# A transformer layer with experts on both sides of attention: the experts taken by pairs of batches, attention's entry moved into the first experts' last units, and the second block's first search moved into attention's last groups

## The chip, the cores and the metric

One core of a Trainium2 chip. The metric is the device time of one execution in microseconds. The kernel computes in fp32; where matmuls carry much weight, each fp32 operand is split into a high and a low part (`_hi`, `_lo`) and three products are summed.

## The reference

Input x is 4 batches of 1024 rows of 256. The layer is experts, attention, experts:

```python
x = x + 0.5 * ffn(layernorm(x), gate_w, w1, w2)
x = x + attn(layernorm(x), W1, b1, Wp, bp)     # 16 heads of 16, causal
x = x + 0.5 * ffn(layernorm(x), gate_w, w1, w2)

def ffn(x, gate_w, w1, w2):                    # 8 experts, hidden 1024
    probs = softmax(einsum('BTC,CE->BTE', x, gate_w))
    top_p, top_idx = top_k(transpose(probs, (0, 2, 1)), 256)   # 256 rows for each batch and expert
    xin = take_along_axis(x[:, None], top_idx[..., None], axis=2)
    y = einsum('BElH,EHC->BElC', gelu(einsum('BElC,ECH->BElH', xin, w1)), w2)
    return zeros.at[b_idx, top_idx].add(y * top_p[..., None])
```

## The kernel before

The program is four blocks, one after the other, each with a barrier of all engines at its end: `norm_block` (layer norm, gate scores and their softmax for all batches; a table of normalized rows and probabilities goes to DRAM), `experts_block` (block 1, adds into `x1`), `attention_block`, and `experts_block` again (block 2, adds into the output).

**Experts.** A unit is one expert for one pair of batches: 512 rows, so there are 16 units in a block (8 experts, 2 pairs). POOL gathers a unit's rows by indirect DMA from the table (L771), PE turns them (L806, `turn_rows`), ACT and DVE split them (`xs_hi` L881, `xs_lo` L932). The unit then has 8 steps j. In each, PE forms 128 hidden columns (`multiply_up`, L820, 6 matmuls of 512 columns), ACT applies Gelu twice (`act_f` L912, `h_hi` L914), DVE takes the low part (`h_lo` L954), and some steps later PE multiplies by w2 (`multiply_down`, L837, 12 matmuls of 256). The list `DOWNS` places these: none at step 2, two at step 6, one at each other step. At step 1 of the next unit DVE scales the result out of PSUM (`scale`, `y` L964), and POOL adds it to DRAM by indirect DMA (L782). At steps 5 and 6 PE turns the next unit's rows, in two halves through one PSUM bank, so the second half waits until DVE has drained the first.

**Weights.** An expert's w1 and w2 (1 MB each) are loaded by SP (L740, L743) and split in 16 pieces by ACT (`w_hi` L890) and DVE (`w_lo` L948). A block has 9 loads (`LOADS`: expert 0 to 7, and 0 again): most experts serve both pairs in two successive units, so that their 16 pieces spread over two units, one at each step. `PIECES` sets the steps; a load for a single unit between gives two pieces at each step.

**The search.** For each pair of batches, the threshold that leaves 256 rows for each expert is found in 15 rounds (`DIGITS`) of two bits. In a round DVE makes three masks (`tries` L475), PE counts them (`route_count`, L562, 8 matmuls of 48 columns), and DVE derives the next digit (`kept` L499, `add` L506, `trial`, `tries`, `thr`, `base`). Then `route_ties` and `route_rank` on PE with `route_fill` and `route_place` on DVE give each row its place, and each unit gets its list of rows: 16 masks on DVE (`hot`, L597), 16 small matmuls on PE (L612), and `index` (L622). The first pair's search and the first 3 lists (`EARLY_LIST`) run at the start of a block, before any unit. The second pair's 15 rounds run in units 0 and 1, one at each step (`ROUNDS`), for its rows are first wanted in unit 3.

**Attention.** Work is written out as lists of steps (`HEAD`, `LOOP`, `END`) which every engine walks. 4 groups of 4 heads for each batch; a group has 12 steps of scores (L1491), exponentials (ACT L1557) and weighing with the values (L1507), and next to them the maxima of the next group (PE L1474, DVE L1622 and L1626). `HEAD` loads batch 0 of x1, loads and splits the weights, normalizes, sets the stacks `sq` and `sk` (POOL, L1385 and L1386) and the values `val` (DVE, L1584), and turns the rows (L1440). `END` walks batch 3 without a next batch, and closes with the projection, the gate and the table for block 2. A queue's steps stand in the order written, on SP too.

## Time and profile before

| | us |
|---|---|
| median of 3 runs | 1832.57 |
| range of the 3 runs | 1830.31 to 1838.18 |
| the profiled execution's own time | 1835.69 |
| its span in the trace | 1833.6 |
| PE busy | 1517.8 (83%) |
| DVE busy | 1161.1 (63%) |
| ACT busy | 766.3 (42%) |
| POOL busy | 480.3 (26%) |

The span is cut in stages: the norm block (0 to 50 us), the first search (50 to 107), the units of block 1 (107 to 516), the way to attention's first matmul (516 to 557), attention (557 to 1356), the second block's first search (1356 to 1412), and the units of block 2 (1412 to 1833). Times in rows of a timeline are microseconds from the span's start. PEclk is the granted clock of TensorE, 1.0 at full speed (2.4 GHz) and 0.5 at half (1.2 GHz).

### The profile page before, as it was taken

How to read it: one execution, taken by the hardware profiler on the slowest of the kernel's cores; microseconds unless marked ns; L12 is line 12 of the kernel's file. 1: busy time of each engine (PE TensorE's matmuls, PEld its weight loads, DVE VectorE, ACT ScalarE, POOL GpSimd, SP SyncE). 2: the span in 40 equal slices, each digit the busy share in tenths (PEclk: the TensorE clock that was granted, in tenths of full speed). 3: DMA queues.
4: the chain of work that ended last, by engine and by line, in shares of the span. 5: the costliest groups of instructions: out<-in, count | busy, mean ns of one | idle time of the engine just before them, and what ended most of it. 6: DMA issues, size and time to landing. Idle time of an engine off the chain costs nothing. (4 is left out here: it accounts for less than half of the span.)

```text
span 1833.6 us, 28906 instructions
## 1 busy us (share of the span) xinstructions
PE 1517.8 (83%) x10384; PEld 1082.7 (59%) x10384; DVE 1161.1 (63%) x3582; ACT 766.3 (42%) x1380; POOL 480.3 (26%) x453
## 2 busy tenths in 40 slices
PE   3268999999923888988999889888833899999997
PEld 2157888888823434453445444543332788888886
DVE  6766465555433877778776877786366855555552
ACT  2134454454411154543554445444611534444542
POOL 2021544444331012101211121112102134444442
PEclk9579999999966698998799889986965999999998
DMA  2813343444232233432333233423022324334432
GB/s 92 278 59 82 55 96 82 93 93 91 34 68 63 61 96 80 86 77 86 83 72 75 92 78 67 86 70 66 1 93 82 81 59 87 80 78 93 93 70 24
DMA packets 87435, 146.83 MB, mean 80 GB/s; under 512 B 10816, under 2 KB 71104, under 8 KB 84160
## 3 DMA queue, kind: packets, MB, share of 16 engines
q1 hardware_dynamic: 62720, 110.91, 22.5%
q0 software_dynamic: 24576, 34.10, 11.5%
q8 instruction: 84, 1.38, 0.3%
q14 instruction: 55, 0.45, 0.1%
HBM read 98.31 MB, written 50.59 MB: 81 GB/s over the span
## 5 line engine op out<-in xcount | busy, mean ns | idle before, releaser
L1557 ACT ACTIVATE expo_a<-bankB_a 128x1024 f32<-128x1024 f32 (+3 forms) x384 | 298.9, 811 | 302.2 <-PE bankB_a L1491 299.8
L912 ACT ACTIVATE act_f<-up 128x512 f32<-128x512 f32 x256 | 153.0, 598 | 425.4 <-PE up L820 425.4
L1474 PE MATMUL bankA_a<-sk_a,sq_a 63*128 63x512 f32 (+3 forms) x768 | 252.0, 463 | 63.5 <-DVE first_top_a L1622 22.1
L837 PE MATMUL down<-w_hi,h_hi 128*128 128x256 f32 x1024 | 297.8, 291 | 0.0
L837 PE MATMUL down<-w_lo,h_hi 128*128 128x256 f32 x1024 | 290.1, 283 | 0.0
L837 PE MATMUL down<-w_hi,h_lo 128*128 128x256 f32 x1024 | 290.0, 283 | 0.0
L948 DVE TENSOR_TENSOR w_lo<-w_in,w_hi 128x256 fp32r<-128x256 f32 x288 | 121.5, 422 | 258.0 <-ACT w_hi L890 257.8
L1474 PEld LDWEIGHTS bankA_a<-sk_a,sq_a 63*128 63x128 f32 x768 | 119.7, 209 | 247.6 <-DVE first_top_a L1622 103.2
L954 DVE TENSOR_TENSOR h_lo<-act_f,h_hi 128x512 fp32r<-128x512 f32 x256 | 176.3, 689 | 84.4 <-ACT h_hi L914 84.4
L1399 POOL TENSOR_SCALAR_AFFINE_SELECT expo_a<-expo_a 128x512 f32<-128x512 f32 x128 | 81.3, 637 | 547.8 <-ACT expo_a L1557 547.8
L820 PE MATMUL up<-xs_hi,w_hi 128*128 128x512 f32 x512 | 206.3, 403 | 3.3 <-DVE xs_lo L932 3.3
L820 PE MATMUL up<-xs_lo,w_hi 128*128 128x512 f32 x512 | 204.5, 399 | 0.0
L1491 PE MATMUL bankB_a<-sq_a,sk_a 64*128 64x512 f32 (+3 forms) x768 | 197.7, 425 | 7.3 <-DMA sq_a<-ntopT_a 4.6
L820 PE MATMUL up<-xs_hi,w_lo 128*128 128x512 f32 x512 | 202.0, 395 | 0.0
L837 PEld LDWEIGHTS down<-w_lo,h_hi 128*128 128x128 f32 x1024 | 196.4, 192 | 4.9
L837 PEld LDWEIGHTS down<-w_hi,h_hi 128*128 128x128 f32 x1024 | 196.1, 192 | 5.3
L837 PEld LDWEIGHTS down<-w_hi,h_lo 128*128 128x128 f32 x1024 | 196.0, 191 | 0.0
L1507 PE MATMUL bankO_a<-expo_a,val_a 128*32 128x512 f32 (+3 forms) x1536 | 179.6, 543 | 1.2 <-POOL expo_a L1399 1.0
L1622 DVE TENSOR_REDUCE first_top_a<-bankA_a 128x1 f32<-128x512 f32 x256 | 167.2, 685 | 18.9 <-PE bankA_a L1474 16.7
L1626 DVE CUSTOM_DVE_ANT_0 bankA_a<-bankA_a,later,first_top_a 128x128 f32<-128x128 f32 (+3 forms) x256 | 132.7, 555 | 36.0 <-PE bankA_a L1474 34.9
L914 ACT ACTIVATE h_hi<-up 128x512 fp32r<-128x512 f32 x256 | 151.9, 594 | 0.0
L771 POOL DMA_INDIRECT rows<-table,slots x128 | 132.6, 1036 | 61.6 <-issue 33.4
(172 smaller groups left out, 2310.7 us busy)
## 6 DMA issues: line engine op xcount, KB each, us to landing
w_in<-in_L_ffn_w_dram SPq DMA_DIRECT2D x36, 1024.0 KB, 5.4
sq_a<-q_rows SPq DMA_DIRECT2D x32, 256.0 KB, 5.4
sk_a<-k_rows SPq DMA_DIRECT2D x32, 256.0 KB, 7.2
table<-row_n SPq DMA_DIRECT2D x4, 1056.0 KB, 8.1
table<-row_a SPq DMA_DIRECT2D x4, 1056.0 KB, 5.3
xin<-in_L_attn_x_dram SPq DMA_DIRECT2D x4, 1024.0 KB, 9.5
xin_a<-x SPq DMA_DIRECT2D x4, 1024.0 KB, 7.1
q_rows<-qk_hi_a SPq DMA_DIRECT2D x16, 256.0 KB
```

Source lines behind the costliest of these rows:

```text
L771: pool.indirect_dma_start(rows[:, u % 2, q, :], None, table, bass.IndirectOffsetOnAxis(lists[:, u % 4, q:q + 1], 0)).then_inc(gathered[u % ...
L820: last = pe.matmul(up[:, j % 2, :], w[:, slot, kc, j * P:(j + 1) * P], x[:, u % 2, kc, :], start=(k == 0), stop=(k == len(terms) - 1))
L837: last = pe.matmul(down[:, q, 0:C], h[:, k, cut], w[:, slot, j, :], start=(j == 0 and m == 0), stop=(j == J - 1 and m == len(terms) - 1))
L912: act.activation(act_f[:, j % 2, :], up[:, j % 2, :], ACT.Gelu)
L914: up_ring.emptied(act.activation(h_hi[:, k % HR, :], up[:, j % 2, :], ACT.Gelu))
L954: dve.tensor_tensor(h_lo[:, k % HR, :], act_f[:, j % 2, :], h_hi[:, k % HR, :].bitcast(F32), ALU.subtract).then_inc(h_ready, 1)
L1474: pe.matmul(bankA[:, k, 0:k1 - k0], sq[rows, g % NS, h % 2, qt * P:(qt + 1) * P], sk[rows, g % NS, h % 2, k0:k1], start=True, stop=True).t ...
L1491: last = pe.matmul(bankB[:, p, x, 0:HALF - cols(i)], sk[rows, g % NS, p, kt * P:(kt + 1) * P], sq[rows, g % NS, p, q0:(half + 1) * HALF], ...
L1507: last = pe.matmul(bankO[32 * h:32 * (h + 1), 0, cols(i):HALF], val[:, kt, v0:v0 + 32], ex[:, i % NX, h, 0:HALF - cols(i)], start=(kt == 0 ...
L1557: ringB.emptied(act.activation(ex[:, i % NX, p:G:2, 0:HALF - cols(i)], bankB[:, p, :, 0:HALF - cols(i)], ACT.Exp, scale=SCALE))
L1622: ringA.emptied(dve.tensor_reduce(before, bankA[:, k, 0:n], AX.X, ALU.max))
L1626: ringA.emptied(dve.tensor_tensor_reduce(bankA[:, k, 0:n], bankA[:, k, 0:n], c.later[:, BANK - n:BANK], 1.0, before if k0 else -3e38, ALU. ...
```

## The change

1. **Experts by pairs.** All 8 experts run for the first pair, then all 8 for the second, in falling order. A block has 15 loads in place of 9, and almost every unit brings the next expert's 16 pieces. `EARLY_LIST` 3 becomes `AHEAD` 2. The second pair's rounds stand at steps 1, 3 and 5 of units 0 to 4 (the count on PE a step earlier), `route_ties` to `route_place` in unit 5. On DVE a round now follows `h_lo` and `scale` as one piece, and all weight pieces follow it. The ring of hidden tiles shrinks from 6 to 5.
2. **Attention's entry in block 1.** A new class `Entry` owns attention's weights, biases and x1 tiles, on the SBUF of the norm block's row tiles. In block 1 SP loads the weights in unit 7 and batch 0 of x1 after the last unit of the first pair; ACT splits in unit 11, DVE in unit 12; the statistics are in unit 12, the normalization in unit 14. POOL no longer waits at the end of block 1 for the last adds to land; the load of batch 2 waits for them. The stacks and values are set in a first step `clear` of `HEAD`. `NS`, the number of stack slots, is 3 in place of 4, and the stack of group 5 is issued after the first top row of group 4.
3. **The second block's first search in attention.** `END` gets the step `open` after step 8 of group 2, then one round at the end of each step, 15 in all, `ties` and `rank` between the last weighings, `hots` and `list` for two units among the closing steps. The banks come from attention's ring `bankA` (3 banks). Block 2 then begins with the 16 `w_lo` pieces of expert 0 and the turned rows.

```diff
-    HR = 6
-    LOADS = list(range(E)) + [0]
-    SLOT = [0, 1, 0, 0, 1, 0, 1, 0, 1]
-    USES = [(0, 0), (1, 0), (2, 0), (2, 1), (1, 1)] + [(n, p) for n in range(3, E) for p in range(2)] + [(E, 1)]
+    HR = 5
+    LOADS = list(range(E)) + list(range(E - 2, -1, -1))
+    SLOT = [n % 2 for n in range(len(LOADS))]
+    USES = [(n, 0) for n in range(E)] + [(n, 1) for n in range(E - 1, len(LOADS))]
...
-    ROUNDS = {(n // J, n % J): n for n in range(DIGITS)}
-    LAST_ROUND = (DIGITS // J, DIGITS % J)
+    ROUNDS = {(n // 3, 1 + 2 * (n % 3)): n for n in range(DIGITS)}
+    COUNTS = {(u, j - 1): n for (u, j), n in ROUNDS.items()}
+    DONE = DIGITS // 3
+    TIES, FILL, RANK, PLACE = ((DONE, j) for j in range(4))
+    SPLIT, STATS, NORM = E + 3, E + 4, E + 6
...
+                if n == SECOND and entry is not None:
+                    entry_weights(entry, nc, sp)
+                if n == SECOND + 2 and entry is not None:
+                    last = max(u for u in range(U) if UNITS[u][1] == 0)
+                    sp.wait_ge(added[last % 2], dma_total(last))
+                    entry_rows(entry, sp)
...
-            for u in (U - 2, U - 1):
-                pool.wait_ge(added[u % 2], dma_total(u))
+            pool.wait_ge(added[U % 2], dma_total(U - 2))
+            if entry is None:
+                pool.wait_ge(added[(U - 1) % 2], dma_total(U - 1))
...
+            if begun is None:
                 route_open(r, dve, chain, 0)
...
+            else:
+                for w in (1, 2):
+                    for j in range(J):
+                        weight_lo(0, w, j)
...
                     hidden_lo(u, j)
                     if j == 1 and u:
                         scale(u - 1)
-                    if n is not None:
+                    if (u, j) in ROUNDS:
+                        n = ROUNDS[u, j]
+                        dve.wait_ge(r.counted, counts_before(1) + n + 1)
+                        route_kept(r, dve, chain, n, at)
+                        route_add(r, dve, chain)
                         route_next(r, dve, chain, 1, n)
...
-    NS = 4
+    NS = 3
...
-    HEAD = Segment([("load",), ("weights",), ("stats",), ("split",), ("norm",)] + X + [("ready",), ("qk", 4, 0), ("qk", 4, 1), ("spill", 4)]
+    HEAD = Segment([("clear",)] + X + [("ready",), ("qk", 4, 0), ("qk", 4, 1), ("spill", 4)]
...
+    SEARCH = {(2, 8): [("open",)], **{(2 + (9 + n) // N, (9 + n) % N): [("count", n)] for n in range(DIGITS)}}
+    END = Segment(list(once([s for g in (1, 2, 3) for s in group(g, ahead=g < 3, nxt=g < 2)], {**RESIDUAL, **SEARCH}))
+                  + [("weigh", 3, N - 2), ("ties",), ("weigh", 3, N - 1), ("sums", 3, 1), ("rank",), ("out", 3, 1)] + ATT
+                  + [("hots", 0)] + PROJ + [("list", 0), ("send",), ("gate_stats",), ("hots", 1), ("rows",)] + ROW
+                  + [("list", 1), ("gate",)], HEAD)
```

DVE in an early unit of an experts block, around a step with `scale` (names: `kept` to `base` are a round, `y` is the scaling, `w_lo` a weight piece). Before, unit 1 without `y`, a round at each step:

```order
L499 TENSOR_SCALAR kept<-spare,digit_f 128x48
L948 TENSOR_TENSOR w_lo<-w_in,w_hi 128x256
L506 TENSOR_REDUCE add<-kept 128x16
L954 TENSOR_TENSOR h_lo<-act_f,h_hi 128x512
L473 TENSOR_TENSOR trial<-base,add 128x48
L475 TENSOR_TENSOR tries<-prob,trial 128x384
L514 TENSOR_TENSOR thr<-thr,add 128x16
L481 TENSOR_TENSOR base<-thr,digit_i 128x48
L948 TENSOR_TENSOR w_lo<-w_in,w_hi 128x256
```

Of the change, unit 1, steps 1 and 2:

```order
L974 TENSOR_TENSOR h_lo<-act_f,h_hi 128x512
L984 TENSOR_SCALAR y<-down,gain 128x256 x4
L505 TENSOR_SCALAR kept<-spare,digit_f 128x48
L512 TENSOR_REDUCE add<-kept 128x16
L480 TENSOR_TENSOR trial<-base,add 128x48
L482 TENSOR_TENSOR tries<-prob,trial 128x384
L520 TENSOR_TENSOR thr<-thr,add 128x16
L488 TENSOR_TENSOR base<-thr,digit_i 128x48
L968 TENSOR_TENSOR w_lo<-w_in,w_hi 128x2x128 x2
L602 TENSOR_SCALAR hot<-slot,place 128x128 x3
L974 TENSOR_TENSOR h_lo<-act_f,h_hi 128x512
```

`kept` and `add` moved from ahead of `h_lo` to behind it, and the pieces behind the round.

PE in the last group of attention (`bankB` scores, `bankO` weighing, `spare` or `bankA` with `tries` a count). Before, three steps:

```order
L1491 MATMUL bankB_a<-sq_a,sk_a 128x512 x4
L1507 MATMUL bankO_a<-expo_a,val_a 32x256 x4
L1491 MATMUL bankB_a<-sq_a,sk_a 128x384 x4
L1507 MATMUL bankO_a<-expo_a,val_a 32x128 x4
L1491 MATMUL bankB_a<-sq_a,sk_a 128x256 x4
```

Of the change:

```order
L1607 MATMUL bankB_a<-sq_a,sk_a 128x512 x4
L1623 MATMUL bankO_a<-expo_a,val_a 32x256 x4
L567 MATMUL bankA_a<-tries,ones 128x48 x8
L1607 MATMUL bankB_a<-sq_a,sk_a 128x384 x4
L1623 MATMUL bankO_a<-expo_a,val_a 32x128 x4
L567 MATMUL bankA_a<-tries,ones 128x48 x8
L1607 MATMUL bankB_a<-sq_a,sk_a 128x256 x4
```

A count stands at the end of each step.

DVE from attention's projection to block 2. Before (`rT_lo_a` splits attention's rows, `xres_a` takes the projection, the rest is the closing normalization):

```order
L1602 TENSOR_TENSOR rT_lo_a<-bankA_a,rT_hi_a 128x512 x4
L1651 TENSOR_TENSOR xres_a<-bankA_a,xres_a 128x512 x4
L141 BN_STATS stats_a<-xres_a 128x6 x8
L145 BN_AGGR mean_var_a<-stats_a 128x2 x8
L148 TENSOR_SCALAR var_eps_a<-mean_var_a 128x8
L163 TENSOR_SCALAR row_a<-xres_a,mean_var_a,rstd_a 128x256 x8
```

Of the change:

```order
L1747 TENSOR_TENSOR rT_lo_a<-bankA_a,rT_hi_a 128x512 x4
L602 TENSOR_SCALAR hot<-slot,place 128x128 x16
L1796 TENSOR_TENSOR row_n<-bankA_a,row_n 128x2x256 x4
L626 TENSOR_TENSOR index<-bankA_a,first 128x4
L141 BN_STATS stats_a<-row_n 128x6 x8
L145 BN_AGGR mean_var_a<-stats_a 128x2 x8
L148 TENSOR_SCALAR var_eps_a<-mean_var_a 128x8
L602 TENSOR_SCALAR hot<-slot,place 128x128 x16
L163 TENSOR_SCALAR row_n<-row_n,mean_var_a,rstd_a 128x256 x8
```

Two runs of 16 `hot` masks and two `index` now stand among the closing steps.

## Rows read from the trace of the kernel before

**Rows 1.** Windows: length, busy PE PEld DVE ACT POOL (instructions), PEclk, DMA share, GB/s.
```profile
107.00:516.00 409.00, 397.06 (x2832) 351.22 (x2832) 230.62 (x688) 192.67 (x415) 157.14 (x129) 0.98 0.35 75
516.00:557.40 41.40, 0.06 (x2) 0.01 (x1) 21.95 (x36) 2.56 (x8) 21.79 (x7) 0.53 0.33 70
```
**Rows 2.** Windows: units 0 to 2 of block 1, unit 1, unit 3.
```profile
107.00:199.00 92.00, 82.61 (x665) 69.74 (x665) 61.39 (x210) 39.23 (x87) 21.96 (x18) 0.93 0.28 70
136.30:169.80 33.50, 29.95 (x290) 25.14 (x289) 25.27 (x83) 14.71 (x35) 7.25 (x4) 0.95 0.33 80
199.00:223.40 24.40, 24.40 (x170) 22.02 (x171) 11.14 (x32) 9.68 (x18) 10.62 (x9) 1.00 0.28 45
```
**Rows 3.** Timeline, DVE, search and close: start, length, instruction [idle before <- releaser].
```profile
1344.67 2.67 DVE L163 TENSOR_SCALAR row_a<-xres_a,mean_var_a,rstd_a 128x256 f32<-128x256 f32 x8 [1.77 <-POOL rstd_a L154]
...
1395.42 2.69 DVE L597 TENSOR_SCALAR hot<-slot,place 128x128 f16<-128x128 f16 x16
1398.80 0.16 DVE L622 TENSOR_TENSOR index<-spare,first 128x4 uint32<-128x4 f32 x1 [0.68 <-PE spare L612]
```
**Rows 4.** Timeline, DVE and ACT: a `scale` step, a plain step, a round.
```profile
143.31 0.68 DVE L954 TENSOR_TENSOR h_lo<-act_f,h_hi 128x512 fp32r<-128x512 f32 x1
143.91 1.65 DVE L964 TENSOR_SCALAR y<-down,gain 128x256 f32<-128x256 f32 x4
...
213.25 0.60 ACT L912 ACTIVATE act_f<-up 128x512 f32<-128x512 f32 x1 [1.74 <-PE up L820]
...
214.37 0.69 DVE L954 TENSOR_TENSOR h_lo<-act_f,h_hi 128x512 fp32r<-128x512 f32 x1 [1.80 <-ACT h_hi L914]
...
1358.43 0.27 DVE L499 TENSOR_SCALAR kept<-spare,digit_f 128x48 f32<-128x48 f32 x1 [0.48 <-PE spare L562]
...
1359.22 0.56 DVE L475 TENSOR_TENSOR tries<-prob,trial 128x384 bf16<-128x384 f32 x1
```
**Rows 5.** Timeline, PE: a count, and the second turn in units 4 and 7.
```profile
146.33 0.37 PE L562 MATMUL spare<-tries,ones 128*128 128x48 bf16 x8 [1.82 <-DVE tries L475]
...
240.95 0.66 PE L806 MATMUL turn<-ident,rows 128*128 128x128 f32 x4 [0.56 <-DVE xs_lo L932]
...
314.05 0.66 PE L806 MATMUL turn<-ident,rows 128*128 128x128 f32 x4 [0.22 <-DVE xs_lo L932]
```
**Rows 6.** Window behind the first of these waits.
```profile
147.50:150.00 2.50, 2.50 (x15) 1.79 (x14) 2.24 (x8) 0.62 (x2) 2.19 (x2) 0.50 0.62 67
```
**Rows 7.** Timeline, all engines: from block 1 to attention's first matmul.
```profile
521.94 1.55 POOL L782 DMA_INDIRECT x<-y,slots  x1 [0.30 <-issue]
...
529.83 0.37 SPq L1314 DMA_DIRECT2D xin_a<-x  x1
...
541.14 6.93 POOL L1385 MEMSET sk_a<- 128x8192 f32 x1
...
542.32 1.98 DVE L1584 MEMSET val_a<- 128x2304 f32 x1 [0.43 <-issue]
544.33 13.00 DVE L1593 TENSOR_SCALAR xin_a<-xin_a,mean_var_x,rstd_x 128x256 f32<-128x256 f32 x8
...
557.39 3.71 PE L1440 MATMUL bankA_a<-ident,xin_a 128*128 128x128 f32 x16 [41.34 <-DVE xin_a L1593]
```
**Rows 8.** Timeline, all engines: from attention's end to block 2's first unit.
```profile
1356.56 0.38 SPq L740 DMA_DIRECT2D w_in<-in_L_ffn_w_dram  x1
...
1356.65 0.07 DVE L487 MEMSET add<- 128x16 int32 x1 [0.94 <-PEq L1214]
...
1367.55 2.56 ACT L890 ACTIVATE w_hi<-w_in 128x256 fp32r<-128x256 f32 x8 [0.67 <-DMA w_in<-in_L_ffn_w_dram]
...
1412.05 0.80 PE L820 MATMUL up<-xs_hi,w_hi 128*128 128x512 f32 x1 [1.41 <-DVE xs_lo L932]
```
**Rows 9.** Window: attention's last group.
```profile
1300.00:1325.00 25.00, 21.25 (x168) 7.50 (x164) 1.37 (x5) 19.03 (x27) 5.08 (x8) 0.93 0.00 1
```
**Rows 10.** Page, costliest groups: the pieces of weights, both blocks together.
```profile
L948 DVE TENSOR_TENSOR w_lo<-w_in,w_hi 128x256 fp32r<-128x256 f32 x288 | 121.5, 422 | 258.0 <-ACT w_hi L890 257.8
```

More of the change, by code:

```diff
@@ new lines, in entry_stats, with entry_moments @@
+def entry_stats(en, dve, chain, t):
+    m = en.moments
+    if t == 0:
+        dve.wait_ge(en.x_loaded, 16)
+    ins = dve.bn_stats(m.stats[:, t, :], en.xin[:, t, :])
+    if t == en.s.TT - 1:
+        chain.did(ins)
+def entry_moments(en, dve, chain):
+    m = en.moments
+    chain.pause()
+    for t in range(en.s.TT):
+        last = dve.bn_aggr(m.mv[:, t, :], m.stats[:, t, :])
+    chain.did(last)
+    chain.settle()
+    dve.tensor_scalar(m.ve[:], m.mv[:, :, 1], LN_EPS, None, ALU.add).then_inc(m.var_ready, 1)
@@ L1030, with entry_norm @@
+def entry_norm(en, dve, t):
+    m = en.moments
+    if t == 0:
+        dve.wait_ge(m.rstd_ready, 1)
+    ins = dve.tensor_scalar(en.xin[:, t, :], en.xin[:, t, :], m.mv[:, t, 0:1], m.rstd[:, t:t + 1], ALU.subtract, ALU.mult)
+    if t == en.s.TT - 1:
+        ins.then_inc(en.an_ready, 1)
 class Segment:
-    FILLS = ("x", "qk", "v", "max", "top", "out", "att", "proj", "row", "gate")
+    FILLS = ("x", "qk", "v", "max", "top", "out", "att", "proj", "row", "gate", "count", "ties", "rank", "list")
```

457 lines of the change are left out of this document (262 added, 195 removed).

## The prediction

> **What bounds the kernel now.** I read the page's slices first, then windows by stage, the waits of PE, and the timeline around each boundary. Within a block's units PE is the bound: 397 of 409 us busy [rows 1]. Two stretches have an idle or nearly idle PE: 41.4 us between block 1 and attention's first matmul, with 0.06 us of PE work, and 55.5 us from block 2's first load to its first `up` [rows 8]. The first is a chain: the last add issued, its landing, the load of x1, statistics, the normalization of 13.00 us, the turning [rows 7]. The second is a chain too, between DVE and PE, one count at a time. A third loss is inside the blocks: units 0 to 2 take 92.0 us, unit 1 alone 33.5, where a unit without a round takes 24.4, so 18.8 us are lost there in each block [rows 2]. The change shortens both chains and rebuilds the third.
>
> **The change part by part**, against the profiled execution's 1835.7 us.
>
> *One list fewer ahead of block 1.* A list is 16 masks, 2.69 us, and 0.68 us of wait for PE with a small add [rows 3]: **-3.5**.
>
> *Attention's entry.* POOL issues its last add until 523.5 [rows 7]; it no longer waits for the landing, and a boundary costs about 0.9 us (DVE's wait at the next one is 0.94 [rows 8]). Rows, weights and normalization are ready, so PE turns at 524.4 instead of 557.39 [rows 7]: **-33.0**. The two memsets of POOL, 6.93 us each [rows 7], now start with the turning; they end near 538.5, while the stacks that need them come behind the turning, the first products and a round trip through DRAM, so they stay hidden. DVE's memset of `val`, 1.98 us, stands ahead of its first low part, which comes behind four turns on PE and a copy on ACT; at most 0.5 is lost. That memset ran inside POOL's 6.93 us and was not slowed, while the normalization beside the same memsets took 13.00 us where eight such instructions elsewhere take 2.67 [rows 3, 7]. The Trainium skill (SBUF — State Buffer, "SBUF: two separate sides") says that VectorE in a two-port mode and GpSimd take their common port pair exclusively, the later one blocked for a whole instruction; the 13.00 us agree, the 1.98 us do not. By the rule DVE's memset would wait one POOL memset of 6.93 us, and the sum below would be some 7 us smaller a gain.
>
> *Block 2's start.* No search; weights and gathers remain. The load is issued at 1356.56 and ACT ends its second half of pieces at 1370.1 [rows 8]. DVE then has the last piece, 0.42 [rows 10], and the first `xs_lo`, some 0.7, and a second turn follows: 0.9 us of PE (a quarter of 3.71 for 16 [rows 7]) and 1.41 of wait [rows 8]. That makes 1373.5; the gathers now share the DMA engines with the loads, for which I add 2 us (between 0 and 6; 11.0 us pass from the issue to the second half's first piece [rows 8], for two loads). First unit at 1375.5 instead of 1412.05 [rows 8]: **-36.5**.
>
> *The rounds in units 0 to 5.* I walk one of units 1 to 4 from its start. Unit 3's 24.4 us [rows 2] are 8 `up` and 8 `down` of PE, two turns and a list; I split them as 1.39, 1.48, 0.42 and 0.45. A count is 0.25 of the 0.37 shown [rows 5], for it overlaps. ACT starts 0.2 behind the end of `up`, DVE's `h_lo` 1.12 behind that and holds DVE 0.6 [rows 4], so 1.31 in all; `scale` 1.57; a round 1.35 from `kept` to masks, 1.60 in all [rows 4]; two pieces 0.67; three masks 0.5. At step 1 `up` ends at 4.47, `h_lo` at 6.38, `scale` at 7.95, masks at 9.35; PE stands at the count of step 2 from 7.34: **wait 2.0**. The same pair, `scale` and a round, cost 1.82 once before [rows 5]; now it comes in four units. At step 4 DVE is behind by its pieces: wait 0.1 to 1.1. At step 5 `h_lo` starts at once, then a round, pieces, masks and `xs_lo`, 3.9 us in all, while PE needs only 3.3 to come to the second turn: **wait 2.0 to 2.3**. With 0.65 for counts the unit takes 30.0. Behind the wait of 1.82 PE ran a whole 2.5 us window at 0.50 [rows 5, 6]; if both waits do this, 1.7 us go each time, the first mostly absorbed in DVE's lateness: 32.2. I take 31.1. Unit 0 has no `scale` but starts cold: 30. Unit 5 has ties and rank, 2.4 us of PE, and a wait of 1.7: 28.7. Units 0 to 5 sum to 183.1; before they took 92.0 and three of 24.4 [rows 2], 165.2. So **+18.0** in each block, **+36.0**. Bounds for a block: nothing but counts, ties and rank, 6 us above 146.4, is -13; every unit as long as unit 1 before [rows 2] is 201, +36.
>
> *Units 6 to 15.* 96 more pieces in a block are 40 us of DVE [rows 10] and about as much ACT, beside PE. Where a unit carries 16 pieces the second turn waits 0.56 against 0.22 with 8 [rows 5]; 7 such units: **+2.4** in each block, **+4.8**. The 6 more loads of 2 MB have 12 us each before a piece is due; the first pair of a block landed within 11 us of issue even together [rows 8]. HR 5 leaves each hidden tile at least one step between its last use and its next writer. Both at 0; if loads came late, each of 12 could cost a few us.
>
> *Entry work in units 11 to 14.* 16 instructions of about 0.35 on DVE in unit 12 put the second turn behind by some 2.5, units 13 and 14 add half: **+3.0** (0 to 6).
>
> *The search inside attention.* In group 3 DVE is busy 1.37 of 25 us [rows 9], so the 12 rounds there have room; but a step is 2.1 us and a count must follow its masks by 1.35 and its `kept`, and PE and ACT share the bound (21.3 and 19.0 of 25). 15 counts at 0.22: +3.3. In group 2 PE already waits on DVE's maxima; `open` and three rounds are 6.0 us of DVE, half shown: +3. Ties, the two waits about them, `rank` (which hides a copy) and `place`: +3.5. The second 16 masks take 2.69 where DVE waits 1.77 for POOL [rows 3], +0.9, and the lists 0.3: together **+11.0**. Below, 4; above, a full round trip of 1.85 for each of 15, and the tail, 35.
>
> NS 3 and the stack of group 5 behind four small rows: 0; the slot written is one whose group is over, and the first use of that stack comes behind all late maxima of group 4.
>
> Sum: -3.5 - 33.0 - 36.5 + 36.0 + 4.8 + 3.0 + 11.0 = **-18.2**, 1817.5 for a profiled execution. That one stood 3.1 us above the median, so 1814.4; I give **1814**.
>
> **The rivals.** (A) The forecast, units 0 to 5 at 179 to 192 us: total -26 to 0 around 1814. Chance 0.57.
>
> (B) The rounds hide. For it: DVE is only 25 of 33.5 us busy in unit 1 [rows 2], and 5 units share what 2 carried. Against it: the order on DVE, where `kept` no longer runs under ACT's Gelu. Units 0 to 5 as long as before: -54, **1778**; at half of it 1796. Chance 0.17.
>
> (C) Slower: DVE is the bound of units 0 to 5. Place: the counts of steps 2 and 4 and the second turn. By my figures DVE has 4.8 of `h_lo`, 5.4 of pieces, 1.6 of `scale`, 4.8 of rounds, 2.7 of masks and 1.4 of `xs_lo`, 20.7 of 24.4 us, and each wait drops the clock. It decides once a unit takes 33.5 on average, as unit 1 did [rows 2]: +36 a block, +18 in all, **1850**; slower by over 0.5% from 32.9 a unit. The Trainium skill (TensorE: Matmul & The Clock Gate, "A second HAM failure mode: psum-queue depth-cycling") says that frequent short idles between groups of matmuls can make the clock swing; by this rule (C) would hold, and rows 6 show one such fall, rows 5 two waits without a visible one. Chance 0.10.
>
> (D) Attention pays for the search: each count holds PE, ACT runs dry and group 3 stretches by 20 or more. For it: PE and ACT both above 19 of 25 us [rows 9]. Against: an idle DVE. +24 more than I took leave **1838**, no change. Chance 0.11.
>
> (E) The entry does not come through: the block's end still holds until the adds land. The load at 529.83 shows that landing, 6.3 us after the last issue [rows 7]: **1821**. Chance 0.05.
>
> **How the numbers follow.** A measurement here can tell some 0.5%, 9 us, from no change. Faster by more than that is below 1823.4: 0.47 of (A), all of (B), (E): 0.69. Slower, above 1841.7: (C) and 0.01 of (D): 0.11. Same: 0.20. The range leaves out (B)'s far half, 0.09, and (C), 0.10: **1788 to 1838**.
>
> **What would show it.** PE's gap at attention's entry near 8 us, the first turn at block 1's end + 8; block 2's first `up` about 19 us after its first load; units 1 to 4 of both blocks at 30 to 32 us, with counts waiting some 2 us on `tries` at step 2 and the second turn 2 us on `xs_lo`; units from 6 on near 24.7; attention from first turn to last about 11 us longer. I am wrong if units 0 to 5 sum to under 175 or over 195, if PE waits on `w_lo` or on DMA in a late unit, or if group 3 grows by over 12 us.

## The result, and the profile after

Eight runs of each kernel, taken by turns, gave a median of 1819.05 us (1811.19 to 1824.0) after the change and 1830.66 (1826.76 to 1838.18) before: a ratio of 0.993, with a 95% interval of 0.9909 to 0.995. The profiled execution after the change took 1820.33 us with a span of 1818.6; its span is 15.0 us shorter than that of before, where the prediction had forecast 18.2 (and 1814 us, with a range of 1788 to 1838, for the time).

So large a change has moved little because two boundaries gained 67 us and the rest gave most of it back. This table sets landmarks of the two profiled executions beside the terms of the prediction. Units are measured from ACT's copy of one unit's second turn (`xs_hi`) to that of the next one's, so "units 6 to 15" are nine intervals and end where the rows of unit 15 are copied.

| stretch | before | after | difference | forecast |
|---|---|---|---|---|
| start of the span to block 1's first `up` | 106.98 | 107.48 | +0.5 | -3.5 |
| units 0 to 5 of block 1 | 160.8 | 177.8 | +17.0 | +18.0 |
| units 6 to 15 of block 1 | 219.3 | 225.0 | +5.7 | +2.4 and +3.0 |
| POOL's last add issued to attention's first turn | 33.9 | 3.8 | -30.1 | -33.0 |
| attention, first turn to block 2's first load | 799.2 | 814.6 | +15.4 | +11.0 |
| block 2's first load to its first `up` | 55.5 | 18.2 | -37.3 | -36.5 |
| units 0 to 5 of block 2 | 159.9 | 174.4 | +14.5 | +18.0 |
| units 6 to 15 of block 2 | 219.2 | 218.9 | -0.3 | +2.4 |

What is left of -15.0 lies in the last unit of each block, -0.3 each. The prediction counted units from first `up` to first `up`. Counted so, units 0 to 5 took 165.0 and 164.1 us before, and take 181.8 and 178.3 after the change, where it had 183.1.

The windows of the changed kernel that answer to [rows 1] and [rows 2], columns as there: the units of block 1 and the way to attention's first turn; then a unit that carries rounds, and one that carries none.

```profile
107.50:539.00 431.50, 404.01 (x2848) 356.86 (x2848) 276.39 (x835) 224.83 (x519) 166.22 (x131) 0.97 0.44 106
539.00:550.20 11.20, 0.00 (x1) 0.04 (x1) 0.70 (x2) 0.00 (x0) 6.41 (x5) 0.69 0.44 47
...
162.10:192.70 30.60, 26.76 (x195) 23.16 (x194) 20.61 (x67) 14.66 (x34) 11.27 (x9) 0.94 0.44 105
308.30:332.40 24.10, 24.10 (x171) 21.57 (x170) 13.96 (x43) 12.40 (x28) 10.95 (x9) 1.00 0.61 146
```

The idle stretch of 41.4 us has become 11.2. The unit with rounds takes 30.6 us: PE idles 3.84 of it, though DVE is busy only 20.6. The one without takes 24.1. The two waits stand in PE's timeline of that unit, where the prediction had walked them:

```profile
177.51 0.36 PE L567 MATMUL spare<-tries,ones 128*128 128x48 bf16 x8 [2.00 <-DVE tries L482]
191.96 0.66 PE L824 MATMUL turn<-ident,rows 128*128 128x128 f32 x4 [1.84 <-DVE xs_lo L952]
```

The windows of the first of them show what followed: PE stands for most of the first window, and in the two behind it the granted clock is 0.61 and 0.71.

```profile
175.00:177.50 2.50, 0.52 (x3) 0.11 (x2) 2.36 (x9) 1.69 (x4) 2.12 (x2) 1.00 0.35 101
177.50:180.00 2.50, 2.48 (x14) 2.07 (x15) 2.50 (x9) 0.00 (x0) 1.97 (x2) 0.61 0.51 52
180.00:182.50 2.50, 2.50 (x15) 2.36 (x15) 1.59 (x7) 1.70 (x4) 2.20 (x2) 0.71 0.69 66
```

At the entry, the answer to [rows 7] on all engines:

```profile
544.87 1.55 POOL L797 DMA_INDIRECT x<-y_last,slots  x1 [0.30 <-issue]
550.01 5.22 POOL L1503 MEMSET sk_a<- 128x6144 f32 x1 [3.59 <-POOLq L674]
550.20 2.15 PE L1556 MATMUL bankA_a<-ident,row_n 128*128 128x128 f32 x9 [11.22 <-SPq L54]
550.56 1.98 DVE L1730 MEMSET val_a<- 128x2304 f32 x1 [10.86 <-PEq L674]
```

POOL's issue ends at 546.42 and nobody works until 550.01. The switch of blocks costs 3.6 us here, where 0.9 had been taken from the next boundary. DVE's memset takes 1.98 us beside POOL's as it did before.

And one event that the prediction had not seen. These rows are POOL's, in units 12 and 13 of block 1, and then PE's first turn for unit 14:

```profile
466.09 1.68 POOL L154 TENSOR_TENSOR rstd_x<-var_eps_x,power 128x8 f32<-128x8 f32 x1 [16.11 <-DVE var_eps_x L1157]
...
467.75 0.18 POOL L780 COPY slots<-index 128x4 uint32<-128x4 uint32 x1
...
478.32 1.07 PE L824 MATMUL turn<-ident,rows 128*128 128x128 f32 x4 [3.45 <-DMA rows<-table,slots]
```

POOL stood 16.1 us for the variance of the entry. Queued behind it were the copy and the gathers of unit 14, whose index DVE had written at 461.34. The rows came late and PE waited 3.45 us, in an interval of 30.2 us instead of 24.4.

### The profile page after: what moved, and what is told of

It is laid out like the page before. It is cut to its first block and busy times, and to the rows that moved or that the text cites. A ratio compares the mean times of both kernels' runs of the same rounds, so it can differ in the third digit from the quotient of the medians.

```text
span 1818.6 us, 29431 instructions
## 1 busy us (share of the span) xinstructions
PE 1529.8 (84%) x10384; PEld 1093.4 (60%) x10384; DVE 1221.5 (67%) x3774; ACT 826.5 (45%) x1572; POOL 492.1 (27%) x453
## 3 DMA queue, kind: packets, MB, share of 16 engines
q0 software_dynamic: 24576, 34.10, 11.2%
## 5 line engine op out<-in xcount | busy, mean ns | idle before, releaser
L855 PE MATMUL down<-w_hi,h_hi 128*128 128x256 f32 x1024 | 301.5, 294 | 0.0
L968 DVE TENSOR_TENSOR w_lo<-w_in,w_hi 128x256 fp32r<-128x256 f32 x480 | 182.6, 419 | 11.5 <-ACT w_hi L910 11.1
L910 ACT ACTIVATE w_hi<-w_in 128x256 fp32r<-128x256 f32 x480 | 174.6, 419 | 30.3 <-DMA w_in<-in_L_ffn_w_dram 30.3
```

The source lines that it names most:

```text
L855: last = pe.matmul(down[:, q, 0:C], h[:, k, cut], w[:, slot, j, :], start=(j == 0 and m == 0), stop=(j == J - 1 and m == len(terms) - 1))
L910: act.activation(hi, whole, ACT.Copy).then_inc(ready, 1)
L968: dve.tensor_tensor(lo, whole, hi.bitcast(F32), ALU.subtract).then_inc(ready, 1)
```

## The experiments

Ratios are against the kernel before, run beside each variant on the same chip; the changed kernel's is 0.993. "Against" says which kernel an edit was made to.

**POOL's rstd behind the next gathers** (against the changed kernel).

```diff
-                if entry is not None and u == STATS:
+                if entry is not None and u == STATS + 1:
                     gate_rstd(entry.moments, pool, 0, c.power)
```

> Against the changed kernel, one line moves: POOL computes the entry's rstd in unit 13, behind the gathers of unit 14 and the adds of unit 12, instead of in unit 12, ahead of them. Theory G (a queue held on POOL): in the changed kernel POOL stands 16.1 us for DVE's var_eps, the index of unit 14 is written at 461.3 and copied only at 467.75, and PE waits 3.45 us for the gathered rows; then the gather is early again, the wait for rows goes, and the interval between the second turns of units 13 and 14, 30.2 us now, becomes 24.5 to 26: 4 to 6 us less in all, with nothing changed in block 2. Rival (DVE's entry work is the price): statistics and low parts hold DVE as before, the interval stays above 29 and the total within 1 us.

Ratio 0.9907 (0.9883 to 0.9931), median 1814.58 us. POOL's queue, and then PE's second turn, in this kernel:

```profile
460.98 0.24 POOL L780 COPY slots<-index 128x4 uint32<-128x4 uint32 x1 [11.66 <-DVE index L626]
...
474.89 2.71 POOL L154 TENSOR_TENSOR rstd_x<-var_eps_x,power 128x8 f32<-128x8 f32 x1
```

```profile
477.73 0.66 PE L824 MATMUL turn<-ident,rows 128*128 128x128 f32 x4 [0.26 <-DVE xs_lo L952]
```

The index is copied at once, the wait for rows is gone, and the interval falls from 30.24 to 25.02 us; units 6 to 15 of block 1 take 220.2 instead of 225.0. Theory G holds: nearly all of the entry's price lay on POOL's queue. What is left of the entry's price is 1.3 us: the same units of block 2, which carry no entry work, take 218.9.

**The round ahead of the scaling** (against the changed kernel).

```diff
                     hidden_lo(u, j)
-                    if j == 1 and u:
-                        scale(u - 1)
                     if (u, j) in ROUNDS:
...
+                    if j == 1 and u:
+                        scale(u - 1)
```

> Against the changed kernel: at step 1 of a unit DVE makes the round of the second search ahead of the scaling of the unit before, not behind it. Theory W (order on DVE makes the waits): the masks come 1.6 us earlier, the wait of PE at the count of step 2, 1.9 to 2.0 us in units 1 to 4, falls to 0.3 to 0.5; the second wait, 1.84 us at the second turn, stays. Units 1 to 4 become 28.5 to 29.5 instead of 30.7: 5 to 8 us less in each block, 10 to 16 in all. Rival C (DVE has too much work in these units, in whatever order): the time reappears at step 4 or at the second turn, units stay at 30 to 31, total within 3 us of the changed kernel.

Ratio 0.9975 (0.9948 to 1.0001), median 1826.37 us, no gain and rather a loss: theory W's numbers missed, and the profiled execution, the fastest of the ten, does not show the whole loss. Its units 0 to 5 take 177.8 and 178.3. PE's waits in one unit show why:

```profile
175.15 0.36 PE L567 MATMUL spare<-tries,ones 128*128 128x48 bf16 x8 [0.43 <-DVE tries L482]
181.82 0.36 PE L567 MATMUL spare<-tries,ones 128*128 128x48 bf16 x8 [2.03 <-DVE tries L482]
190.18 0.66 PE L824 MATMUL turn<-ident,rows 128*128 128x128 f32 x4 [1.84 <-DVE xs_lo L952]
```

The wait at step 2 fell to 0.43, as expected, and came back as 2.03 at step 4: the scaling now stands behind the round, and by the order of DVE's queue it delays the low parts of steps 2 and 3 and the round behind them. By this run alone rival C, too much work on DVE, would have looked right.

**Each round ahead of the low part** (against the changed kernel).

```diff
-                    hidden_lo(u, j)
-                    if j == 1 and u:
-                        scale(u - 1)
                     if (u, j) in ROUNDS:
...
+                    hidden_lo(u, j)
+                    if j == 1 and u:
+                        scale(u - 1)
```

> Against the changed kernel: each round of the second search stands ahead of the low part of its step, where DVE waits for ACT's Gelu anyway, and not behind it and the scaling. Theory W (order on DVE makes the waits): by the durations of the changed kernel's rows masks are ready over 1 us before the next count, the low parts come 0.5 to 1.4 us later than now, which nobody waits for, and both the wait at the count of step 2 (1.9 to 2.0) and that at the second turn (1.8) go; units 0 to 4 take 25 to 27 instead of 30.6, unit 5 27 to 29: 16 to 26 us less over both blocks, and no stretch of them below a granted clock of 0.95. Rival C (DVE's amount of work sets the pace): units 0 to 4 stay at 29.5 or more, total gain under 6 us. Rival K (counts and switches on PE are the price, not waits): waits go, but units stay at 28 or more.

Ratio 0.9696 (0.9626 to 0.9766), median 1775.97 us. One unit of block 1, and PE's waits in it:

```profile
154.30:181.00 26.70, 25.20 (x195) 21.87 (x194) 20.28 (x67) 14.51 (x35) 11.53 (x9) 1.00 0.49 120
```

```profile
172.88 0.36 PE L567 MATMUL spare<-tries,ones 128*128 128x48 bf16 x8 [0.64 <-DVE tries L482]
180.26 0.66 PE L824 MATMUL turn<-ident,rows 128*128 128x128 f32 x4 [0.86 <-DVE xs_lo L952]
```

The same instructions now take 26.7 us. Idle time falls from 3.84 to 1.50, and PE's busy time from 26.76 to 25.20, since the clock is 1.00 and not 0.94: 2.3 us of waits took 1.6 us more with them. Units 0 to 5 take 158.8 us in both blocks, 19.0 and 15.6 less. That is over the 16 to 26 that the expectation gave, which was worked out too low: its own unit lengths make some 38 at least. Unit 5 missed its 27 to 29 us: it takes 29.9, and a later run, with its fill of the places ahead of the low part, shows why. Rival C falls. DVE has room for the rounds; it was the place of each round in its queue that made PE wait.

**The first search of block 2 out of the attention** (against the changed kernel).

```diff
         r = Route(nc, s, c, sb, sem, prob, index) if begun is None else begun
+        begun = None
...
-    END = Segment(list(once([s for g in (1, 2, 3) for s in group(g, ahead=g < 3, nxt=g < 2)], {**RESIDUAL, **SEARCH}))
+    END = Segment(list(once([s for g in (1, 2, 3) for s in group(g, ahead=g < 3, nxt=g < 2)], RESIDUAL))
```

The steps of ties, rank, masks and lists also leave the end of `END`.

> Against the changed kernel: the first search and lists of the second block are taken out of the attention and stand ahead of its units again, as in block 1; all else is as changed. My account: attention from first turn to block 2's first load gives back 13 to 15 us (814.6 to about 800; the kernel before had 799.2), and block 2's first load to first up grows from 18.2 to 53 to 56, so 21 to 24 us slower in all. Rival (the search inside attention costs little, the 15 us come from something else: three slots instead of four, the later stack, shared buffers): attention gives back under 5 us and the whole is 31 or more slower. Rival D2 (the search pays nothing): attention gives back over 25.

Ratio 1.0051 (1.0018 to 1.0084), median 1839.69 us. First load to first `up` is 55.5 us again. From batch 3's residual load to its output, this kernel, then the changed one, then the one with each round ahead:

```profile
1235.40:1328.10 92.70, 76.79 (x480) 36.48 (x480) 41.73 (x117) 44.71 (x63) 16.57 (x21) 0.80 0.11 23
```

```profile
1240.80:1346.70 105.90, 87.70 (x696) 45.51 (x693) 70.72 (x235) 44.72 (x62) 16.90 (x20) 0.76 0.10 20
```

```profile
1218.20:1321.00 102.80, 85.76 (x696) 44.28 (x696) 70.80 (x236) 44.81 (x63) 16.90 (x20) 0.78 0.10 21
```

The kernel before took 92.8 there, so slots, later stack and shared buffers cost nothing in it. The search costs 10 to 13 us in this stretch and 0.6 behind it, about the forecast of 11.0, and is a gain of some 21 us net. From first turn to block 2's first load attention gave back 18.1 us, more than the 13 to 15 expected; 4.3 of them lie ahead of the search (686.4 against 690.6), where the last section shows a spread of that size.

**POOL waits for the landing again** (against the changed kernel).

```diff
-            if entry is None:
-                pool.wait_ge(added[(U - 1) % 2], dma_total(U - 1))
+            pool.wait_ge(added[(U - 1) % 2], dma_total(U - 1))
```

> Against the changed kernel: at the end of block 1 POOL waits again until its last add has landed, as in the kernel before. In the changed kernel 3.6 us pass between the end of POOL's last issue (546.42) and the next block's first work (550.01); in the kernel before 6.3 us passed (523.49 to 529.83), landing included. Theory L (a switch behind POOL's issues costs 3.6 us by itself, the landing 2.7 more): the gap of 3.6 becomes 6.3, PE's idle time at the entry 13.9 instead of 11.2, total +2.7. Rival (the switch already waits for the landing in some way): no difference, gap 3.6 to 4.0. Rival (E) of the prediction, that the landing counts 6.3 by itself: gap about 9.9, +6.3.

```profile
544.13 1.55 POOL L797 DMA_INDIRECT x<-y_last,slots  x1 [0.31 <-issue]
551.73 5.22 POOL L1502 MEMSET sk_a<- 128x6144 f32 x1 [6.04 <-POOLq L674]
551.92 2.79 PE L1555 MATMUL bankA_a<-ident,row_n 128*128 128x128 f32 x12 [13.67 <-SPq L54]
```

The idle time on POOL becomes 6.04 us instead of 3.59. Theory L holds: the landing is worth 2.5 us (2.7 was expected), not 6.3, and 3.6 us of the boundary stay whether or not POOL waits. What the 3.6 consist of was not tried; the boundary in front of block 2, where POOL has issued nothing just before, shows 0.8 from the start of SP's last store to that of the next load. In the total the 2.5 us can't be told (ratio 0.9915, 0.9887 to 0.9942).

**Both first edits together** (rstd later, rounds ahead).

> Against the changed kernel both edits together: each round ahead of the low part of its step (43 us less by itself, of which 38 in the traces) and POOL's rstd behind the gathers of unit 14 (4.7 us less in block 1 by the trace). If they are independent: second turns of units 13 and 14 apart by 24.5 to 26, units 1 to 4 at 26.7, total 4 to 6 us under the kernel with the rounds first alone, about 1771. Rival: the time behind the gather was hidden by something that the faster units uncover; then nothing over 1 us.

Ratio 0.9692 (0.9657 to 0.9727), median 1780.09 us, which is not under the 1776 of the rounds alone. In the blocks the two add up as expected: units 6 to 15 of block 1 take 220.2 and the interval is 25.01. But attention took 822.6 us in this profile against 808.4; the last section shows how much it varies. Unit 5, with nothing changed in it, took 28.4 us here and 29.9 in the last, so a single unit with a wait varies by 1.5. The total can't decide about 5 us; the interval behind POOL's wait, 25.01 against 30.31, can.

**Fill ahead, and next unit's rows ahead of the weights** (against both together).

```diff
+                    if (u, j) == FILL:
+                        dve.wait_ge(r.counted, counts_before(1) + DIGITS + 1)
+                        route_fill(r, dve, chain, at)
                     hidden_lo(u, j)
...
+                    if u + 1 < U and j in (TURN_AT, TURN_AT + 1):
+                        rows_lo(u + 1, j - TURN_AT)
...
                     for n, w, k in PIECES.get((u, j), []):
                         weight_lo(n, w, k)
```

ACT's `rows_hi` moves in the same way.

> Against the kernel with both edits: two more moves of the same kind. The fill of unit 5 stands ahead of its low part too (PE waits 1.6 us for it now, and the clock dips behind it, the unit taking 29.9), and the rows of the next unit are split ahead of the weight pieces of steps 5 and 6, on ACT and DVE. Theory W: unit 5 falls to 26.5 to 28, 2 to 3.5 us in each block; the wait at the second turn goes from 0.86 to about 0.2 in units 0 to 4 and from 0.26 to 0 in the later ones: units 0 to 4 at 26.0 to 26.3, steady units at 24.1; total 8 to 13 us less. Rival: ACT or DVE then waits for the turning with the pieces queued behind it, and the unit becomes no shorter or longer: steady units at 24.4 or more.

Ratio 0.9602 (0.9574 to 0.9629), median 1759.88 us. Units 1 to 4 take 25.7, unit 5 26.15 instead of 28.4, steady units 23.94 instead of 24.4: 21 us over both blocks, where the whole was expected to win 8 to 13. The rival, that something else would then wait, is not seen.

**The search spread over the last batch** (against both together).

```diff
-    SEARCH = {(2, 8): [("open",)], **{(2 + (9 + n) // N, (9 + n) % N): [("count", n)] for n in range(DIGITS)}}
+    SEARCH = {(1, 0): [("open",)], **{(1 + (2 + 2 * n) // N, (2 + 2 * n) % N): [("count", n)] for n in range(DIGITS)},
+              (3, 8): [("ties",)], (3, 10): [("rank",)], (3, 11): [("hots", 0)]}
```

The masks and lists at the end of `END` move up too.

> Against the kernel with both edits: the search inside the last batch of the attention has a count at every second step from group 1 on, and its ties, rank and lists beside the last steps of group 3 rather than behind them. The search now costs 11 to 14 us (residual load of batch 3 to block 2's first load: 121 to 124 us against 110 without it). Theory T (its price is the round trips to DVE, 4.2 us of waits and what the clock loses behind them, and the work in the serial tail, some 4 us): it falls to 114 to 117, total 4 to 8 us less, PE's waits on tries under 1 us. Theory D (its price is its own PE time beside an engine pair that is already full): no more than 2 us less. Rival (maxima of groups 1 and 2 already press DVE): it becomes longer than 124.

Ratio 0.9722 (0.969 to 0.9753). PE no longer waits for `tries`, 4.2 us before, but from the residual load to block 2's first load this takes 124.8 us against 124.6. That fits theory D and, being over 124, the rival of the maxima too. And this stretch leaves a part out: `open` and three counts now stand ahead of the residual load. From ACT's last copy in the group before group 1 to block 2's first load the spread takes 151.0 us against 147.6, a loss of 3.3. PE also waits 4.2 us for the lists' masks. A wait of 3.7 on DVE's `ntopT` stands in for one of 4.7 on the DMA that carries it.

**The masks of a list moved off steps 1 and 2** (against the kernel with fill and rows ahead).

```diff
-        for j, span in enumerate([(0, 3), (3, 6), (6, 9), (9, 12), (12, 14), (14, 16)]):
+        for j, span in enumerate([(0, 4), (4, 5), (5, 6), (6, 9), (9, 12), (12, 14), (14, 16)]):
```

> Against the kernel with all four moves (units 1 to 4 at 25.7, steady units at 23.94): of the 16 masks of a list, those of steps 1 and 2 fall from 3 to 1 each and stand in steps 0 and 6 instead. PE still waits 0.6 us once a unit for the masks of the count at step 4, behind the scaling, the pieces and the list's masks of steps 1 and 2. Theory W: that wait goes to 0.2 or less, units 1 to 4 take 25.1 to 25.4, 3 to 5 us less over both blocks, which is about what a comparison can tell. Rival: the mask added ahead of the first round or of the list makes a new wait at step 2 or 7; nothing gained or up to 3 us lost.

Ratio 0.9533 (0.9499 to 0.9566), median 1749.6 us: the lowest median here of a kernel that leaves nothing out, 4.7% under the kernel before where the change alone is 0.7% under it. Units 1 to 4 take 25.4, and PE's waits on `tries` in them fall to 0.4 us over four units. The blocks give 4 us of the difference to the last; the totals have more, which 4 runs and attention's spread leave open.

**One tile of eight in each count of the attention** (against the kernel with fill and rows ahead; this one leaves work out).

```diff
-    for t in range(r.s.TT):
-        last = pe.matmul(at.count, r.c.ones[:], r.tries[:, :, t, :], start=(t == 0), stop=(t == r.s.TT - 1))
+    n_t = r.s.TT if r.full else 1
+    for t in range(n_t):
+        last = pe.matmul(at.count, r.c.ones[:], r.tries[:, :, t, :], start=(t == 0), stop=(t == n_t - 1))
```

`full` is false for the counts inside the attention alone.

> This one leaves work out: in the search inside the attention each count multiplies only the first of its eight tiles, so the thresholds of the first pair of batches are found from an eighth of the tokens; DVE's rounds, the waits and the slots of the ring are the same. From batch 3's residual load to its output the kernel with four moves takes 103.9 us, against 92.7 without the search. Theory D (the search pays for PE's own time and for the clock): 15 counts of 0.29 to 0.36 us fall to about 0.06, so 3.5 to 4.5 us less, 99 to 101. Rival R (it pays for the round trip to DVE and for the slots that it holds): 102.5 or more. Total 3 to 5 us less, or nothing that can be told.

Ratio 0.9555 (0.9517 to 0.9593), against 0.9602 of the kernel that it was made from; the two intervals overlap. 105.2 us from residual load to output, not 99 to 101 (the kernel that it was made from has 103.9, with the same DVE work). Seven eighths of the counts' matmuls are gone and nothing came back that can be seen within the 4 us by which equal kernels differ there: theory D as put there falls, and rival R's figure, 102.5 or more, is met.

**The search spread, its lists at better places** (against the kernel with fill and rows ahead).

```diff
+              (3, 8): [("ties",)], (3, 10): [("rank",)]}
...
+                  + [("weigh", 3, N - 2), ("weigh", 3, N - 1), ("hots", 0), ("sums", 3, 1), ("out", 3, 1), ("list", 0)] + ATT
```

> Against the kernel with four moves: counts at every second step of the attention's last batch from group 1 on, ties and rank beside steps 8 and 10 of group 3, and the lists' masks where DVE waits for the last weighing (a spread before had cost 4.2 us of PE's waiting for masks, and came out even). Theory T (waits for tries, equal and fits, 5.9 us in all, and the clock behind them are part of the search's price, and the earlier spread lost by its lists what it won by its counts): residual load to block 2's first load falls from 122.1 to 115 to 118. Theory D: the clock and PE's own time are the price wherever the counts stand: 120 to 124.

Ratio 0.9579 (0.9538 to 0.9621). 120.7 us instead of 122.1: not theory T's 115 to 118 but inside theory D's 120 to 124, and no different from the 120.9 to 124.7 of the kernels with the search at its first place. Here too the stretch leaves out what moved ahead of it. Group 1, from ACT's last copy of the weighing of the group before to that of its own, first with fill and rows ahead, then spread:

```profile
1173.30:1214.10 40.80, 34.09 (x209) 15.65 (x211) 28.21 (x89) 20.32 (x29) 9.52 (x9) 0.89 0.40 92
```

```profile
1178.40:1228.60 50.20, 41.40 (x256) 19.39 (x256) 41.08 (x129) 20.32 (x28) 9.75 (x9) 0.79 0.32 74
```

The rounds put 13 us more on DVE beside the maxima of the next group, and group 1 grows by 9.4 us. The groups behind it win about as much back. Moving the counts moved their price.

**16 masks more ahead of block 1, and no counts in the attention** (against the kernel with the masks moved; the second part leaves work out).

```diff
+                for k in range(2 * s.TT):
+                    dve.tensor_scalar(r.hot[:, k // s.TT, k % s.TT, :], c.slot[:], ...)
...
-    SEARCH = {(2, 8): [("open",)], **{(2 + (9 + n) // N, (9 + n) % N): [("count", n)] for n in range(DIGITS)}}
+    SEARCH = {(2, 8): [("open",)]}
```

Behind `open` DVE now also makes two masks for the ties (`over`, `equal`), which otherwise follow the last round.

> Two edits in stretches that don't touch, against the kernel with all five moves (first up of block 1 at 107.5; residual load to output of batch 3 at 103 to 106 us with the search, 92.7 without). First: 16 masks more on DVE, 2.7 us, behind the two lists ahead of block 1, as much as the third list that was dropped. Theory A (the lists are hidden behind the gather, for whose rows PE waits 4.75 us): first up stays within 0.3 of 107.5. Rival: it moves by 2.5 or more. Second, which leaves work out: the 15 counts of the search inside the attention and DVE's rounds for them are left out, so every token passes the first pair's threshold; ties, rank and lists stay. If the counts and rounds are the price: 92.7 plus 2 to 5 for what stays, 95 to 98. If ties, rank and lists in the last steps are: 101 or more.

Ratio 0.9508 (0.9476 to 0.954). The masks on DVE, and PE's first turn and first `up`:

```profile
97.37 2.94 DVE L1012 TENSOR_SCALAR hot<-slot,place 128x128 f16<-128x128 f16 x16
```

```profile
102.12 1.12 PE L824 MATMUL turn<-ident,rows 128*128 128x128 f32 x4 [4.87 <-DMA rows<-table,slots]
...
107.18 0.79 PE L838 MATMUL up<-xs_hi,w_hi 128*128 128x512 f32 x1 [1.41 <-DVE xs_lo L952]
```

Theory A holds: 2.9 us more on DVE move nothing, as PE waits 4.87 us for rows whose index was written before. In the attention, from residual load to output:

```profile
1197.50:1298.20 100.70, 84.38 (x577) 41.34 (x576) 49.00 (x151) 45.17 (x63) 16.90 (x21) 0.75 0.11 22
```

100.7 us lies between the two forecasts, over 98 and 0.3 under 101. Against the 102.8 to 106.6 of the eight kernels with the whole search at this place, counts and rounds are worth 2 to 6 us; against 92.7 without a search, what stays is worth 8. Where the two lie is read from ACT's last copy of the weighing of each group (`oT_a`):

| stretch | no search | no counts | one tile of eight | changed kernel | fill and rows ahead | spread, better places |
|---|---|---|---|---|---|---|
| group 1 | 39.9 | 40.0 | 41.1 | 40.6 | 40.8 | 50.2 |
| group 2 | 39.9 | 43.5 | 43.2 | 43.2 | 44.0 | 41.0 |
| group 3 | 21.3 | 22.1 | 27.2 | 27.8 | 26.9 | 22.4 |
| from there to the output | 14.5 | 17.8 | 17.6 | 18.1 | 16.3 | 15.5 |

So what stays without counts does not all lie in the steps at the end. 3.6 us lie in group 2, where only `open` and these two masks stand. PE waits for a maximum queued behind them, and a window soon after runs at a clock of 0.50:

```profile
1247.38 0.50 PE L1592 MATMUL bankA_a<-sk_a,sq_a 63*128 63x512 f32 x1 [1.12 <-DVE first_top_a L1771]
...
1250.00:1252.50 2.50, 2.50 (x14) 0.83 (x6) 0.63 (x2) 0.40 (x2) 0.64 (x1) 0.50 0.00 0
```

Another 3.2 lie in the closing steps, with 16 masks twice and two lists; here without counts, then without a search:

```profile
1280.40:1298.20 17.80, 13.01 (x120) 12.15 (x120) 10.76 (x35) 2.99 (x5) 0.00 (x0) 0.71 0.00 1
```

```profile
1313.60:1328.10 14.50, 10.31 (x68) 9.40 (x68) 6.03 (x10) 2.77 (x5) 0.00 (x0) 0.88 0.00 1
```

The counts and rounds show in group 3: it takes 25.8 to 27.8 us in the eight kernels, against 22.1 without them, and 27.2 with one tile of eight.

## Why the prediction came out as it did, step by step

The total, -15.0 against -18.2, lies well within its range, and forecast (A) is the case that came true, though block 2's units 0 to 5, at 178.3, lie just under its 179. That the total is only 3 us off is partly luck: the steps missed by 11.6 us one way and 8.5 the other. One of the prediction's own signs of being wrong came: PE waited on DMA in a late unit, 3.45 us for the rows of unit 14. The others did not: no sum of units 0 to 5, counted its way, was under 175 or over 195, and group 3 grew by 6.5 us, not by 12. Other marks were missed too: the gap at the entry was 11.2 us and not 8, and units from 6 on without entry work stood at 24.1 to 24.4 and not near 24.7.

*One list fewer, -3.5: wrong.* PE's first turn waited 1.09 us for gathered rows before and waits 4.75 now: the 3.7 between them is what the list had taken, and 16 masks put back cost nothing. The dropped list ran beside the gather of the first, which has the same landing with or without it. The step had counted a duration without asking what else was under way to the same PE instruction.

*Attention's entry, -33.0: measured -30.1.* The mechanism is right. The size fell short by the switch of blocks, 3.6 us and not 0.9. The figure came from a boundary ahead of which POOL was idle; [rows 7] already held the other one, in the 6.3 us between POOL's issue and the load. Rival (E) put all 6.3 down to the landing; the landing is 2.5. The Trainium skill (SBUF — State Buffer, "SBUF: two separate sides") names, on DVE's side of the lock, an instruction in a two-port mode, or one with two SBUF inputs against a GpSimd instruction that reads SBUF. DVE's memset has no input, and no run here shows that it was in a two-port mode. So its 1.98 us beside a POOL memset of 5.22 are not the disagreement that the prediction saw in them, and the 7 us less that it derived from them has no ground in this section or in a run.

*Block 2's start, -36.5: measured -37.3.* The mechanism is right; taking the search back out restored 55.5 us. For the gathers beside the loads 2 us had been added; ACT ended its second half of pieces 14.4 us after the load against 13.5 before, 0.9 later.

*Rounds, +18.0 a block: measured +17.0 and +14.5.* The two waits stood where they had been walked, 2.0 and 1.84 us, with the lower clock behind them, and units took 30.6 for 31.1. By first `up` the blocks measured +16.7 and +14.2; the forecast of unit 5, 28.7 with its clock, came once (28.4) and missed once (29.9). It was the order on DVE, named against rival (B), that set the waits: another order takes the same instructions in 26.7, and a third in 25.4. Rival (C) is excluded as a matter of DVE's work. The granted clock fell to 0.61 behind a wait of 2.00 us, and a unit with waits of 0.64 and 0.86 ran at 1.00 throughout. The Trainium skill (TensorE: Matmul & The Clock Gate, "A second HAM failure mode: psum-queue depth-cycling") describes a kernel in which frequent short idles of PE between groups of matmuls make the clock swing between its two levels. The trace agrees for the unit with the wait of 2.00, and the unit with the shorter waits shows no such swing.

*Units 6 to 15, +2.4 a block: wrong.* Where no entry work stands, in block 2, they are 0.3 us shorter together, with intervals of 24.07 to 24.41 against 24.36. The wait of 0.56 at the second turn, taken from one unit of before, did not come back: in units of 16 pieces without entry work the changed kernel waits 0.25 or 0.26 there, and in those at 24.1 not at all. One row had been taken for a rule of all units with so many pieces.

*Entry work, +3.0: measured +6, by another cause.* The prediction looked at DVE alone. POOL's `rstd` stood in POOL's queue ahead of the gathers of unit 14; moving it took 4.8 back, and 1.3 over block 2's same units stay for DVE and all else of the entry. The +6 are measured against those units, the table's +5.7 against the kernel before.

*The search in the attention, +11.0: measured +15.4, of which 13.1 and 0.6 in its own stretch.* Over eight kernels with the search at the same place the stretch from residual load to output took 102.8 to 106.6 us, 10 to 14 over the one without. The remaining 1.7 of the 15.4 lie ahead of the search, within attention's own spread. The step that was mis-sized is the counts' in group 3: 15 counts had been given 3.3 us, as PE's own time, and group 3 alone grew by 6.5 (27.8 against 21.3 without a search). Of that 0.8 stays without counts. One tile of eight in each count leaves 27.2, so PE's own time for the counts was not the price; PE's waits for masks are over half of it, 2.8 us on `tries` and 0.9 on `equal` in the changed kernel. The other terms came near: for group 2, 3 had been given and 3.3 were found; for ties, rank, masks and lists 4.7, where the closing steps grew by 3.6 and group 3 by 0.8. Rival (D), a group 3 longer by 20, did not come. An end to the waits on `tries` did not pay, as the rounds then stood beside group 1's maxima on DVE and lengthened that group by 9.4.

What stays open is how much of each part is the wait and how much the clock behind it. The granted clock from residual load to output was 0.74 to 0.80 in the nine kernels that have counts at the first place, and 0.80 in both without a search; but in the two spreads it was 0.84 and 0.87, with 106.3 and 103.0 us. So the clock alone is no answer.

## What to carry to other kernels

When work for a second pipeline is woven into a full one, ask for each piece what its queue holds in front of it and what it holds up behind, on every engine that touches it: here the place of each round on DVE was worth 35 us over both blocks, and that of one small POOL instruction 5. Where a piece is moved out of one stretch, compare stretches that hold both its old place and its new one. A single reordering that moves a wait from one step to another does not show that the engine is full; look at which wait comes last, and move the piece to where its engine idles anyway. Before work is counted as saved, find the instruction that waits for it and see what else that one waits for.

## What the runs showed of the hardware that was not expected

Attention's part ahead of the search varied by 15 us, from 683.2 to 698.0 us over the profiles of the changed kernel and its variants, the two spreads left out; they have the same instructions there. The windows from the first turn to batch 3's residual load, of the kernel with fill and rows ahead and of the one with the masks moved, whose attention is the same:

```profile
514.00:1197.40 683.40, 588.75 (x3558) 302.64 (x3558) 514.45 (x1540) 306.77 (x422) 102.77 (x120) 0.89 0.35 80
```

```profile
512.30:1209.80 697.50, 610.04 (x3558) 311.08 (x3558) 515.79 (x1540) 308.39 (x422) 102.97 (x120) 0.85 0.34 78
```

The count of PE's instructions is the same; its busy time is 21 us longer at a mean granted clock of 0.85 instead of 0.89, while DVE, ACT and POOL are busy as long as before. That spread is why totals here say little about 5 us, and why single stretches were compared. It is no matter of the kernel alone: four executions of the one with the masks moved took 1743.9 to 1762.3 us, at mean granted clocks of 0.905 and 0.891, and the profile is of the slowest. What sets the clock apart from one execution to the next was not found.

The other surprise is the switch of blocks: 3.6 us behind a POOL that has just issued indirect DMAs, 0.8 where it has not. That POOL's issues are the reason is an inference from these two boundaries; no run varied them.
